# A many-layer attention and feed-forward program: layer 0's route loads and down products, and layer 3's down weights, put elsewhere

## The diff under test

Layer 2's value weight, its bias and the gate weight are loaded at the end of layer 0's attention instead of in routing. Routing loads ring group 0, layer 2's key weight, and groups 1 to 3; the loads of layer 1's weights and layer 3's gate and up weights are issued in the expert loop's block. In the loop the down products come one block later, from three buffers of hidden rows that ScalarE and VectorE now fill in place. The last two of the six pieces (layer 3's down weights) leave the loop: they are loaded in layer 1's attention into memory that layer 2's feed-forward uses later, and are rounded, transposed and copied in layer 1's feed-forward by a new class. The step tables change with it.

```diff
                         load_weights(sp, grp)
+                    sp.dma_start(env.w_v[:], a["L2_xattn_Wkv"].rearrange("(k p) o -> p k o", p=P)[:, :, D:2 * D]).then_inc(env.values_loaded, 16)
+                    with nc.allow_non_contiguous_dma(reason="two values a partition"):
+                        sp.dma_start(env.v_bias[:], a["L2_xattn_bkv"][D:2 * D].rearrange("(k p) -> p k", p=P)).then_inc(env.values_loaded, 16)
+                    sp.dma_start(env.gateT[:], a["l0f_gateT"].rearrange("(k p) e -> p k e", p=P)).then_inc(env.gate_loaded, 16)
                     sp.wait_ge(rest_loaded, 16)
...
 KEYS_AT = ((1, 2, 3, 4, 5), (6, 7, 8, 9, 10), (9, 12, 13, 14, 15), (15, 17, 18, 19, 20), (21, 22, 23, 24, 25), (26, 27, 28, 29, 30), (30, 32, 33, 34, 35), (35, 37, 38, 39, 40))
-MX_AT = ((0, 4, 5, 6, 7, 8), (8, 10, 12, 13, 14, 15), (17, 18, 19, 20, 21, 22), (23, 25, 26, 27, 28, 29), (31, 32, 33, 34, 36, 37), (37, 39, 40, 41, 42, 43))
-SUMS_AT, TOTALS_AT = (0, 2, 5, 16, 26, 36), (6, 28, 38)
-TERNARY_AT = (17, 12, 20, 29, 34, 40)
-L2F_LOADS_AT, MX_LOAD_AT = (8, 20, 32), 12
-KEY_LAG, MX_LAG = 3, 3
-TURNS = sorted([(first + 7 + half, "v", 2 * o + half) for o, first in enumerate(ROUND_VALUES_AT) for half in range(2)]
+MX_AT = ((3, 5, 6, 8, 10, 11), (13, 15, 16, 18, 20, 21), (23, 25, 26, 28, 30, 31), (33, 35, 36, 38, 40, 41))
+SUMS_AT, TOTALS_AT = (5, 7, 9, 16, 26, 36), (11, 28, 38)
+TERNARY_AT = (17, 13, 20, 29, 34, 40)
+L2F_LOADS_AT = (8, 20, 32)
+VALUE_LAG, KEY_LAG, MX_LAG = 10, 3, 4
+TURNS = sorted([(first + VALUE_LAG + half, "v", 2 * o + half) for o, first in enumerate(ROUND_VALUES_AT) for half in range(2)]
                + [(steps[4] + KEY_LAG + t, "k", NT * u + t) for u, steps in enumerate(KEYS_AT) for t in range(NT)]
...
         self.ps, self.ps_t = st.ps("ps_ahead", [P, DEPTH, V_CHUNK]), st.ps("ps_turn", [P, 8, P], BF16)
-    def load_values(self, sp):
+    def load_keys(self, sp):
         a, g = self.a, self.sem
-        sp.dma_start(self.w_v[:], a["L2_xattn_Wkv"].rearrange("(k p) o -> p k o", p=P)[:, :, D:2 * D]).then_inc(g["v_loaded"], 16)
-        with self.nc.allow_non_contiguous_dma(reason="two values a partition"):
-            sp.dma_start(self.v_bias[:], a["L2_xattn_bkv"][D:2 * D].rearrange("(k p) -> p k", p=P)).then_inc(g["v_loaded"], 16)
+        sp.dma_start(self.w_k[:], a["L2_xattn_Wkv"].rearrange("(k p) o -> p k o", p=P)[:, :, 0:D]).then_inc(g["k_loaded"], 16)
+        sp.dma_start(self.k_bias[:], a["L2_xattn_bkv"][0:D].partition_broadcast(P)).then_inc(g["k_loaded"], 16)
     def load(self, sp):
...
         H = a["l1f_downT"].shape[0]
+        self.load_mx(sp, 0)
         for j, w in enumerate(("up", "gate")):
...
         sp.dma_start(env.l1f_down[:], a["l1f_downT"].rearrange("(r p) d -> p r d", p=P)).then_inc(g["l1f_loaded"], 16)
-        sp.dma_start(self.w_k[:], a["L2_xattn_Wkv"].rearrange("(k p) o -> p k o", p=P)[:, :, 0:D]).then_inc(g["k_loaded"], 16)
-        sp.dma_start(self.k_bias[:], a["L2_xattn_bkv"][0:D].partition_broadcast(P)).then_inc(g["k_loaded"], 16)
-        self.load_mx(sp, 0)
         self.load_mx(sp, 1)
     def load_mx(self, sp, j):
-        w = self.a[("L3_ffn_w_gate", "L3_ffn_w_up", "L3_ffn_w_down")[j]]
+        w = self.a[("L3_ffn_w_gate", "L3_ffn_w_up")[j]]
     def load_l2f(self, sp, j):
...
         g = self.sem
-        if b == MX_LOAD_AT:
-            sp.wait_ge(g["mx_made"], 2)
-            self.load_mx(sp, 2)
         for j, at in enumerate(L2F_LOADS_AT):
...
             dst, src = env.KT[:, :, i * P:(i + 1) * P], self.ps_t[:]
-        elif i < 4:
+        else:
             W = MX_WIDE // KD
...
             src = self.ps_t[:].rearrange("p (r k) o -> p k r o", k=KD)
-        else:
-            dst, src = env.l3f_down[:, :, (i - 4) * P:(i - 3) * P], self.ps_t[:]
         self.nc.scalar.copy(dst, src).then_inc(self.sem["copied"], 1)
...
                 def _(sp):
-                    sp.dma_start(gateT[:], a["l0f_gateT"].rearrange("(k p) e -> p k e", p=P)).then_inc(gate_loaded, 16)
-                    ahead.load_values(sp)
-                    for i in range(RING):
+                    load_weights(sp, 0)
+                    ahead.load_keys(sp)
+                    for i in range(1, RING):
                         load_weights(sp, i)
-                    ahead.load(sp)
                 @block.gpsimd
...
         with Stage(nc, "l0f") as st:
-            half, hid = (st.sb(s, [P, DEPTH, T]) for s in ("half", "hid"))
+            HIDS = 3
+            hid = st.sb("hid", [P, HIDS, T])
             ps_g, ps_u, ps_y = st.ps("ps_g", [P, DEPTH, 512]), st.ps("ps_u", [P, DEPTH, 2, T]), st.ps("ps_y", [P, NT, D])
...
                 def _(sp):
+                    ahead.load(sp)
                     for i in range(RING, GROUPS):
...
                         i, j = divmod(b, GROUP)
-                        r, s = rows[b], b % DEPTH
+                        r, s = rows[b], b % HIDS
                         pe.wait_ge(hid_made, b + 1)
...
                         ahead.tensor(pe, b)
-                        downs(b)
+                        if b > 0:
+                            downs(b - 1)
+                    downs(NB - 1)
                 @block.scalar
...
                         act.wait_ge(g_made, b + 1)
-                        if b >= DEPTH:
-                            act.wait_ge(hid_made, b - DEPTH + 1)
-                        nc.scalar.activation(half[0:r, s, :], ps_g[0:r, s, 0:T], ACT.Silu).then_inc(silu_made, 1)
+                        if b >= HIDS:
+                            act.wait_ge(down_made, b - HIDS + 1)
+                        nc.scalar.activation(hid[0:r, b % HIDS, :], ps_g[0:r, s, 0:T], ACT.Silu).then_inc(silu_made, 1)
                         ahead.scalar(act, b)
...
                     for b in range(NB):
-                        r, s = rows[b], b % DEPTH
+                        r, s, o = rows[b], b % DEPTH, b % HIDS
                         dve.wait_ge(silu_made, b + 1)
                         dve.wait_ge(up_made, b + 1)
-                        if b >= DEPTH:
-                            dve.wait_ge(down_made, b - DEPTH + 1)
-                        nc.vector.tensor_tensor(half[0:r, s, :], half[0:r, s, :], ps_u[0:r, s, 0, :], ALU.mult).then_inc(half_made, 1)
+                        nc.vector.tensor_tensor(hid[0:r, o, :], hid[0:r, o, :], ps_u[0:r, s, 0, :], ALU.mult).then_inc(half_made, 1)
                         dve.wait_ge(half_made, b + 1)
                         if b < RB:
-                            nc.vector.tensor_tensor(hid[:, s, :], half[:, s, :], ps_u[:, s, 1, :], ALU.mult).then_inc(hid_made, 1)
+                            nc.vector.tensor_tensor(hid[:, o, :], hid[:, o, :], ps_u[:, s, 1, :], ALU.mult).then_inc(hid_made, 1)
                         else:
-                            nc.vector.tensor_scalar(hid[0:r, s, :], half[0:r, s, :], env.gates[0:r, 4:5], None, ALU.mult).then_inc(hid_made, 1)
+                            nc.vector.tensor_scalar(hid[0:r, o, :], hid[0:r, o, :], env.gates[0:r, 4:5], None, ALU.mult).then_inc(hid_made, 1)
                         ahead.vector(dve, b)
...
     Q, K = range(2)
+    env.down_x, env.down_loaded = env.ctx.enter_context(nc.sbuf_tensor("down_x", [P, 2, MX_WIDE], F32)), env.sem("down_loaded")
     c_twice = env.c_twice = env.ctx.enter_context(nc.sbuf_tensor("c_twice", [P, KD, NT * BPT, 2, S], F32))
...
                 sp.dma_start(w_o[:], a["l1x_oT"].rearrange("(k p) o -> p k o", p=P)).then_inc(g("o_loaded"), 16)
+                sp.dma_start(env.down_x[:], a["L3_ffn_w_down"].rearrange("(r p) c -> p r c", p=P)).then_inc(env.down_loaded, 16)
             @block.gpsimd
...
         out_bias = st.sb("out_bias", [P, D])
-        gate, val = st.sb("gate", [P, NT, H]), st.sb("val", [P, NT, H])
+        gate, val = st.sb("gate", [P, NT, H]), env.down_x
         iq = st.sb("iq", [P, NT, H], BF16)
...
         self.ctx.close()
+class DownMx:
+    LINKS = (2, 2, 1, 1, 1, 0)
+    PIECES = 2
+    def __init__(self, nc, a, env, st):
+        self.nc, self.a, self.env = nc, a, env
+        self.x, self.loaded = env.down_x, env.down_loaded
+        self.work, self.shared = st.sb("mx_work", [P, MX_WIDE]), st.sb("mx_shared", [P, 3, MX_WIDE // MX_BLOCK])
+        self.out, self.ps = st.sb("mx_out", [P, self.PIECES, MX_WIDE], BF16), st.ps("mx_ps", [P, MX_WIDE // P, P], BF16)
+        self.step, self.made, self.turned, self.copied = (st.sem(f"mx_{s}") for s in ("step", "made", "turned", "copied"))
+    def vector(self, dve, i, part):
+        nc = self.nc
+        split = lambda v: v.rearrange("p (b i) -> p b i", i=MX_BLOCK)
+        blocks = MX_WIDE // MX_BLOCK
+        low, high, least = (self.shared[:, j, :].unsqueeze(2).to_broadcast([P, blocks, MX_BLOCK]) for j in range(3))
+        x, work = self.x[:, i, :], self.work[:]
+        link = Steps(dve, self.step, sum(self.LINKS) * i + sum(self.LINKS[:part]))
+        if part == 0:
+            dve.wait_ge(self.loaded, 16)
+            if i > 0:
```

(58 more changed lines are left out.)

## What the kernel has to compute

```python
# layer 0
logits = x @ gate_w.T
scores = jax.nn.softmax(logits, axis=-1)
topk_w, topk_i = jax.lax.top_k(scores, K)
h = jax.nn.silu(x @ wg_e) * (x @ wu_e)          # for each expert, scanned
return (acc + h @ wd_e * w_e[:, None], None)
shared = jax.nn.silu(x @ swg) * (x @ swu) @ swd
# layer 1, all three weights ternary
hidden = jax.nn.silu(up) * gate
return jnp.einsum('bse,de->bsd', hidden, wd)
# layer 2, keys and values from the context
kv = (cond @ Wkv + bkv).reshape(1, -1, 2, H, hd)
# layer 3: _q_w rounds to a small float with one exponent per 32 weights
return _mx_linear(inter, w_down)                # einsum of _q_act(x) and _q_w(w)
```

## The kernel as it stood

| what | value |
|---|---|
| time, median of 3 runs | 677.83 us (674.8 to 677.9) |
| the profiled execution's own time | 674.63 us |
| its span (slowest core) | 672.9 us |
| spans of the 8 cores | 661.3 to 672.9 us |
| TensorE busy (PE) | 530.0 us, 79% |
| VectorE busy (DVE) | 469.3 us, 70% |
| ScalarE busy (ACT) | 384.2 us, 57% |
| 16 DMA engines, hardware queue | 40.0%, 68.62 MB |

### Profiler output for the unedited kernel

How to read it: one execution, slowest core, us unless ns; L and a number is a source line. 1 busy time by engine, 2 the same in 40 slices (tenths; PEclk the granted TensorE clock), 3 DMA queues, 4 the chain that set the end, 5 groups by cost and what they waited for, 6 DMA issues and landing times. The chain is left out here.

```text
span 672.9 us, 9797 instructions; the slowest of 8 cores (661.3 to 672.9 us)
## 1 busy us (share of the span) xinstructions
PE 530.0 (79%) x3196; PEld 372.8 (55%) x3196; DVE 469.3 (70%) x1172; ACT 384.2 (57%) x866; POOL 51.9 (8%) x80
## 2 busy tenths in 40 slices
PE   1799899974789987999888578886887783499753
PEld 0688788862377776888676447641222222165622
DVE  4588888873259897988784761248888881837465
ACT  6588788861364468655654232258888882335321
POOL 1122222210010000000000500100000000020000
PEclk9999999987989999999999997995555555659976
DMA  8402222203963416543420208108999993200000
GB/s 263 160 1 95 95 95 94 95 0 89 314 182 98 157 48 203 165 134 95 156 81 0 80 1 270 47 1 131 166 160 154 162 160 71 72 0 1 1 0 17
DMA packets 103075, 69.25 MB, mean 103 GB/s; under 512 B 72976, under 2 KB 98672, under 8 KB 101872
## 3 DMA queue, kind: packets, MB, share of 16 engines
q1 hardware_dynamic: 103024, 68.62, 40.0%
HBM read 51.57 MB, written 0.26 MB: 77 GB/s over the span
## 5 line engine op out<-in xcount | busy, mean ns | idle before, releaser
L2073 ACT ACTIVATE l2x_r<-l2x_ps_s,l2x_shift,l2x_q_scale 128x512 int16<-128x512 f32 (+1 forms) x96 | 87.4, 918 | 16.0 <-DVE l2x_shift L2104 15.0
L2088 DVE TENSOR_REDUCE l2x_top<-l2x_ps_s 128x1 f32<-128x512 f32 (+1 forms) x96 | 79.7, 863 | 14.2 <-PE l2x_ps_s L2040 13.8
L2040 PE MATMUL l2x_ps_s<-KT,l2x_QT 64*128 64x512 bf16 x128 | 67.8, 608 | 23.4 <-ACT l2x_r L2073 21.2
L1175 PE MATMUL l0f_ps_y<-l0f_down,l0f_hid 128*128 128x256 f32 (+1 forms) x188 | 50.8, 392 | 11.5 <-DVE l0f_hid L1208 11.1
L339 PE MATMUL l0x_ps<-l0x_w_buf,KT 128*128 128x256 f32 (+1 forms) x256 | 51.0, 343 | 8.1 <-ACT KT L478 6.5
L1163 PE MATMUL l0f_ps_g<-HT,l0f_up 128*128 128x256 f32 (+1 forms) x188 | 50.0, 390 | 4.0 <-PEq L1041 4.0
L1163 PE MATMUL l0f_ps_u<-HT,l0f_up 128*128 128x256 f32 (+1 forms) x188 | 49.9, 389 | 0.0
L339 PEld LDWEIGHTS l0x_ps<-l0x_w_buf,KT 128*128 128x128 f32 x256 | 40.5, 199 | 13.0 <-issue 5.7
L1175 PEld LDWEIGHTS l0f_ps_y<-l0f_down,l0f_hid 128*128 128x128 f32 (+1 forms) x188 | 32.4, 190 | 20.1 <-DVE l0f_hid L1208 15.0
L2040 PEld LDWEIGHTS l2x_ps_s<-KT,l2x_QT 64*128 64x128 bf16 x128 | 10.4, 105 | 57.9 <-ACT l2x_r L2073 54.1
L1163 PEld LDWEIGHTS l0f_ps_g<-HT,l0f_up 128*128 128x128 f32 (+1 forms) x188 | 36.3, 194 | 9.5 <-issue 4.4
(11 more groups left out here) (451 smaller groups left out, 1171.7 us busy)
## 6 DMA issues: line engine op xcount, KB each, us to landing
l0f_up<-in_l0f_up SPq DMA_DIRECT2D x23, 512.0 KB, 4.4
l0x_w_buf<-in_l_w SPq DMA_DIRECT2D x8, 1024.0 KB, 5.9
l0f_down<-in_l0f_down SPq DMA_DIRECT2D x23, 256.0 KB, 5.5
l0x_p_buf<-in_l_p SPq DMA_DIRECT2D x8, 512.0 KB, 7.7
l3x_wo<-in_l3x_o SPq DMA_DIRECT2D x1, 2048.0 KB, 13.7
CT<-in_ctxT SPq DMA_DIRECT2D x1, 1792.0 KB, 19.9
l1f_up<-in_l1f_upT SPq DMA_DIRECT2D x1, 1024.0 KB, 10.8
l1f_up<-in_l1f_gateT SPq DMA_DIRECT2D x1, 1024.0 KB, 13.3
```

The costliest lines, as they stand in the source:

```text
L1175: ins = nc.tensor.matmul(ps_y[:, n, :], hid[0:r, s, n * P:(n + 1) * P], down[0:r, i % RING, j, :], start=(b == 0 and n == 0), stop=(b == N ...
L2040: ins = nc.tensor.matmul(bank_of(bank, width)[:, c:c + L2_BANK], QT[rows, h // PAIR, n * P:(n + 1) * P], KT[rows, h // PAIR, first + c:fir ...
L2073: nc.scalar.activation(r[:, m % TURNS_OUT, first:first + width], bank_of(bank, width), ACT.Exp, scale=q_scale[:, n, h:h + 1], bias=shift[: ...
L2088: nc.vector.tensor_reduce(top[:, m % DEPTH, k:k + 1], bank_of(bank, width), AX.X, ALU.max).then_inc(topped, 1)
```

## Measured

The edit saved 2.6% of the run time.

The changed kernel takes 659.38 us (median, 658.09 to 660.73) against 677.25 us for the kernel before on the same chip: ratio 0.974, 95% interval 0.970 to 0.978, or 17.9 us less. The profiled execution of after has a span of 657.2 us (core 5). The busy times of the two pages hardly differ: TensorE 528.5 us (530.0 before), VectorE 469.3 (469.3), ScalarE 384.1 (384.2). So it isn't work that went.

A forecast was written before the change was run, and what follows sets the result against it. Layer 0's feed-forward was taken as held by TensorE from 158 us on. From 677.8 us, routing -8, loop -9 and layer 1's feed-forward +1.5 gave 662 us, range 654 to 670; chance of faster 0.92.

The forecast's parts named there:

- Routing, forecast -8: Layer 0's routing: value loads moved earlier and fewer megabytes issued at its end together save 8 us.
- the early loads of the value weight: Start of routing: value projections no longer sit 5.91 us for weight and bias; counted as 5 to 6 us.
- the emptier queue at routing's end: End of routing: about 5 MB fewer issued, so nearly 3 us of TensorE's 3.98 us wait goes.
- The loop, forecast -9: Expert loop: later down products, two weight pieces off VectorE and 1.2 us of transposes off TensorE save 9 us.
- the wait of 11.5 us for hidden rows: Expert loop: TensorE's waits before down products; one block later gives some 1.1 us a block, so most vanish.
- the moved transposes: Expert loop: 1.2 us of transposes leave TensorE with the two weight pieces, within the -9.
- Layer 1's feed-forward, forecast +1.5: Layer 1's feed-forward: about 17 us of moved VectorE work mostly hides; transposes and late products cost 1.5 us.
- 15.6 us before six of them: Layer 1's feed-forward: VectorE idles 15.6 us ahead of six 0.48 us products, room for 2.4 us of passes a block.
- The load in layer 1's attention: Layer 1's attention: the 1 MB load is off the path, with no cost counted.
- The strongest objection, 687 us: Vector pieces delay layer 1's hidden products 17 us, five megabytes eat the loop's 9 us: 687 us; slower had chance 0.03.

## Review

### Why the prediction was right

The time fell by 17.9 us, and the main cause stands in two stretches: routing gave 8.4 us and the expert loop 11.1 us; layer 1's feed-forward took back 1.0.

**Routing, forecast -8, measured -8.4: right, but its two parts don't add as they were put.** The forecast gave 5 to 6 us to the early loads of the value weight and 3 us to the emptier queue at routing's end. Each was undone by itself. With the value loads back in routing the stretch took 24.9 us, with the five megabytes back at routing's end 26.1, with both as before 28.1, with neither 19.7. So early values alone are worth 2.0 us and the emptier queue alone 3.2, together 8.4. On the chip of these two runs a kernel with the old routing took 26.6 us in this stretch and one with the new routing 20.3, which gives 0.5, 1.7 and 6.3: the sizes are uncertain by a microsecond or two, but either way both together are worth far more than the two alone added up. The block ends when both TensorE's chain and SyncE's last issue are done; shortening one shows only what the other leaves. With only the values early, on one core routing's work was done at 178.8 us, SyncE issued until 186.0, and the loop's first product started at 186.46 after TensorE had stood 8.57 us.

**The loop, forecast -9, measured -11.1: right in its causes, wrong in where the time sat, and near in size partly by luck.** The forecast said that most of the wait of 11.5 us for hidden rows ahead of the down products would vanish when these come a step later. On the eight cores that wait was 10.6 us on average and is still 8.3, now mostly ahead of the gate products, which need the hidden rows to be done with their PSUM bank. The step that failed is that most of this wait would vanish: putting the down products later does shorten it, and the new step tables use most of that up. With the change but the down products in their old step the wait was 14.7 us and the loop 176.8 us. With the later down products, the old tables (the first weight piece at step 3) and the last two pieces left out, the wait was 3.4 us, but transposes stood 4.8 us for their bank; with the new tables it is 8.3 us, and that wait of the transposes is gone. So, as far as these runs compare, the tables moved a wait and gained nothing by it. What the traces show gone, as means over the eight cores, is 2.3 us of the wait for hidden rows, 4.8 us in which transposes stood for their bank (two lots of turned values and weight pieces came close together; the new tables part them), and 5.0 us of busy TensorE: 1.2 us of transposes moved away, and matmuls that no longer run at the lower clock (the granted clock of the loop was 0.98 on average, now 1.00). That is 12.1 less 0.5 us of a new wait for the ring's load, 11.6 us, against 11.4 for the mean of the loop. The forecast had counted only the first of these and the moved transposes.

A second way through the loop goes by causes, from the kernel before onwards: later down products alone 181.0 to 178.8 us; with the first weight piece at step 3 instead of 0, 173.2; with the last two pieces left out as well, 169.4; the whole change 169.9 (178.8 is from another chip than 173.2 and 169.4, so part of that step may be the chip's). The later down products were worth 2.2 us alone, because VectorE stood at step 0 up to 7.7 us for weights that came last in the queue (in the kernel before up to 9.5 us, 3.1 on average), a wait that the forecast passed over. Without that wait they and the table's number are worth 7.8, and the two pieces 3.8. The rest of the new tables shows no gain in the loop's time, though in the whole change the loop also starts at the full clock.

**Layer 1's feed-forward, forecast +1.5, measured +1.0.** The forecast was that VectorE's work for the two weight pieces would hide in the time that it idles there. The passes of 1.2 us do fill that time, which fell from 19.8 us before the eight hidden products to 4.2. The forecast counted 15.6 us before six of them, as its rows ended before the last two.

**The load in layer 1's attention, forecast off the path.** That stretch took 38.2 us before and 38.8 after; three runs of other kernels without the load took 36.9 to 37.5 us and three with it 38.4 to 39.3. It may cost about a microsecond; no run isolates it.

**The strongest objection, 687 us, didn't happen.** It had the five megabytes loaded at the loop's start delay the ring of expert weights, and the moved passes of VectorE hold up layer 1's feed-forward. The queue was as slow as feared (one issue took 7.38 us), but the wait for ring weights was 1.5 us at most on a core. The passes cost at most the 1.0 us of layer 1's feed-forward.

### What to carry to other kernels

A block that closes over all engines also waits for the engine that only issues DMAs: loads that nobody needs in that block belong behind its start, and moving compute earlier gains little while the queue still holds the end. When a consumer is put later, look at the next wait on the same producer (here the PSUM bank) and at every wait on the producer's own path, and count waits on all tiles of the stretch, not only on the largest row. Compare the stretch, core by core, rather than the time of the slowest core, when one change is split into parts.

### What the runs showed of the hardware

The cost of a wait includes the clock after it. Behind a wait of 3.98 us the loop's first four gate products took 1.85 us, behind 1.35 us they took 1.10. The first 2 us of the loop, before on core 1 and after on core 5:

```profile
185.40:187.40 2.00, 1.95 (x5) 1.63 (x6) 0.00 (x0) 1.35 (x2) 0.85 (x3) 0.56 0.96 239
```

```profile
178.20:180.20 2.00, 2.00 (x10) 1.70 (x11) 0.00 (x0) 1.63 (x2) 0.97 (x3) 1.00 0.00 0
```

The granted clock was 0.56 in the one, near the 1.2 GHz level, and 1.00 in the other, 2.4 GHz. Putting only the five megabytes back, with 8.57 us of waiting on one core, made the whole loop 1.8 us longer (171.7 against 169.9 us). The Trainium skill says in "TensorE: Matmul & The Clock Gate", Part 1, that half rate is the resting state of TensorE's clock and that activity releases it; these rows agree.

The length of the program's last part goes with the same clock. From layer 2's last score product to the end a core took 109 to 111 us or 114 to 116 us, before and after alike (before, two cores of eight at 115; after, three at 114 to 115). The windows of after, core 0 (111.2 us) and core 1 (114.3 us), 40 us behind that mark:

```profile
571.90:581.90 10.00, 8.99 (x52) 6.46 (x51) 4.33 (x16) 2.96 (x10) 4.89 (x11) 0.96 0.00 0
```

```profile
579.00:589.00 10.00, 9.44 (x35) 7.56 (x35) 3.22 (x14) 1.72 (x7) 4.87 (x11) 0.50 0.00 0
```

In the same stretch one core runs near the 2.4 GHz level and gets 52 matmuls through, the other stays at 1.2 GHz with 35. All eight cores of after divide this way: in these 10 us the granted clock was 0.50 on the three cores that took 114 to 115 us, and 0.96 to 1.00 on the five that took 109 to 111. Why the clock rises on one core and not on the other isn't known from these runs; a difference of 4 us between two single executions can be this alone.
